# Merging the B and W products of a chunk's triangular solve, and projecting q by features, in a fused attention and expert layer

### What is the reference?

```python
# x (16, 2048, 1024) float32; 16 heads of 64; chunks of 64 rows
h = layernorm(x)
q, k, v = proj(h, Wq), proj(h, Wk), proj(h, Wv)
k = k / max(norm(k), 1e-12)                      # per head
def t_step(M, kv):                               # one row after another
    Mk = M @ k_t
    return M - alpha * outer(Mk, k_t) + beta * outer(v_t, k_t)
def chunk_step(M, qkv):                          # chunk by chunk
    scores = where(triu(1), -inf, q_i @ k_i.T / 8)
    out = softmax(scores) @ v_i + 0.1 * q_i @ M
    M = scan(t_step, M, (k_i, v_i))
    return M, out
x = x + concat(out) @ Wo.T
# second part: layernorm, and in each group of 16 rows an expert layer:
# every expert takes the row with its highest logit, relu(row @ f1 + bias) @ f2,
# and the result goes back to that row
x = x + experts(layernorm(x))
```

### What was edited?

B and W no longer have products and buffers of their own. A tile `bw` of 2048 columns holds [B | W] side by side, and one product per head and sequence, A(k-1) against both (128 columns), leaves the new B and A times the old W in a PSUM buffer of 2048 columns; the identity's products then add the old W to its half alone. The first product in each PSUM bank has the flag that clears the bank's accumulation. The eviction is split by heads: even ones by VectorE, odd ones by ScalarE. The last two factors stay separate (`factor4`, `factor5`). PSUM is cut anew: `psX` has 2048 columns, `psY` 1024, and the attention's output is accumulated in `psX`. q is projected with the weights as the stationary operand, so that its features come out on partitions, and its transposition and VectorE's copy of it go. The order of work on all engines is new, v has a fourth buffer.

```diff
-            def power_b(u, k):
-                s.wait_ge(s_pb, 4 * u + k)
-                s.copy(B[k][:], psX).then_inc(s_b, 1)
+            def odd_heads(u, k):                       # ScalarE
+                s.wait_ge(s_pbw, 4 * u + k)
+                s.copy(bw[k - 1][:, :].rearrange("p (b h c) -> p b h c", b=2, c=64)[:, :, 8:16, :],
+                       psX2.rearrange("p (h b c) -> p b h c", b=2, c=64)).then_inc(s_bwo, 1)
...
-                for kc in range(lo, hi):
-                    ins = t.matmul((psD0, psD1)[hf][:, :], xn_fm[i % 2][:, kc * 128:(kc + 1) * 128],
-                                   wq_sb[:, kc * 1024 + hf * 512:kc * 1024 + hf * 512 + 512],
-                                   start=(kc == 0), stop=(kc == 7))
+                for oc in range(lo, hi):               # q_part
+                    col = hf * 512 + oc * 128
+                    for kc in range(8):
+                        ins = t.matmul((psD0, psD1)[hf][:, oc * 128:oc * 128 + 128],
+                                       wq_sb[:, kc * 1024 + col:kc * 1024 + col + 128],
+                                       xn_fm[i % 2][:, kc * 128:(kc + 1) * 128],
+                                       start=(kc == 0), stop=(kc == 7))
...
+            def power_b_and_factor(u, k):
...
+                both = (bk[u % 3] if k == 1 else bw[k - 2])[:, :].rearrange("p (b x) -> p b x", b=2)
+                for h in range(NH):
+                    hr = hrow(h)
+                    for s in range(2):
+                        r, c = home(h, s, k - 1) * 64, home(h, s, k) * 64
+                        t.matmul(psX[c:c + 64, hr * 128:hr * 128 + 128], A[k - 1][r:r + 64, hr * 64:hr * 64 + 64],
+                                 both[r:r + 64, :, at(h, k - 1):at(h, k - 1) + 64],
+                                 start=(h // 2 % 4 == 0), stop=False, tile_position=(r, c), skip_group_check=True)
+                new = psX[:, :].rearrange("p (h b c) -> p h b c", b=2, c=64)
+                for q in range(2):
                     for par in range(2):
                         for half in range(2):
...
+                            ins = t.matmul(new[c:c + 64, hr:hr + 4, 1, :], ident_bf[r:r + 64, r:r + 64], old,
+                                           start=False, stop=True, tile_position=(r, c), skip_group_check=True)
+                ins.then_inc(s_pbw, 1)
...
+            def even_heads(u, k):                      # VectorE
+                v.wait_ge(s_pbw, 4 * u + k)
+                v.tensor_copy(bw[k - 1][:, :].rearrange("p (b h c) -> p b h c", b=2, c=64)[:, :, 0:8, :],
+                              psX1.rearrange("p (h b c) -> p b h c", b=2, c=64)).then_inc(s_bwe, 1)
```

More of the change, by code:

```diff
@@ L190, in phase_a @@
     s_ai = sem("s_ai")
[L191 to L194, removed]
+    s_pbw = sem("s_pbw")
+    s_bwo = sem("s_bwo")
+    s_bwe = sem("s_bwe")
+    s_pf4 = sem("s_pf4")
+    s_w4 = sem("s_w4")
+    s_pf5 = sem("s_pf5")
+    s_wf = sem("s_wf")
     s_ph = sem("s_ph")
@@ L238, in phase_a @@
         rk = sb(pa, "rk", [128, 16], F32)
-        q_tm = sb(pa, "q_tm", [128, 1024])
-        k_tm = [sb(pa, f"kt{b}", [128, 1024]) for b in range(3)]
+        bk = [sb(pa, f"bk{b}", [128, 2048]) for b in range(3)]
         k_fm = [sb(pa, f"kf{b}", [128, 1024]) for b in range(3)]
-        v_tm = [sb(pa, f"vt{b}", [128, 1024]) for b in range(3)]
+        v_tm = [sb(pa, f"vt{b}", [128, 1024]) for b in range(4)]
         g_sb = sb(pa, "g_sb", [128, 1024])
@@ L245, in phase_a @@
         AI5 = sb(pa, "AI5", [128, 1024])
-        B = [sb(pa, f"B{k}", [128, 1024]) for k in range(5)]
-        W = [sb(pa, f"W{k}", [128, 1024]) for k in range(2)]
+        bw = [sb(pa, f"bw{k}", [128, 2048]) for k in range(1, 5)]
+        W4 = sb(pa, "W4", [128, 1024])
         Wf = sb(pa, "Wf", [128, 1024])
@@ L260, in phase_a, with by_parity, parities @@
         psD1 = ps(pa, "psD1", [128, 512])
-        psXY = ps(pa, "psXY", [128, 2048])
-        psWW = ps(pa, "psW", [128, 1024])
-        psX, psY, psW = psXY[:, 0:1024], psXY[:, 1024:2048], psWW[:, :]
+        psX = ps(pa, "psX", [128, 2048])
+        psYY = ps(pa, "psY", [128, 1024])
+        psX1, psX2, psY = psX[:, 0:1024], psX[:, 1024:2048], psYY[:, :]
         psT = psD0[:, :].bitcast(BF16)
-        psT1 = psD1[:, :].bitcast(BF16)
-        gram_scores = psXY[:, :].rearrange("p (h b c) -> p h b c", b=2, c=64)
+        gram_scores = psX[:, :].rearrange("p (h b c) -> p h b c", b=2, c=64)
         ka_fm = [kaq[:, 0:1024] for kaq in kaq_fm]
         q_fm = [kaq[:, 1024:2048] for kaq in kaq_fm]
+        k_tm = [b[:, 1024:2048] for b in bk]
         def heads(ap):
             return ap.rearrange("p (h c) -> p h c", c=64)
+        def by_parity(ap):
+            return ap.rearrange("p (a b c) -> p b a c", a=8, b=2)
+        def parities(ap):
+            return ap.rearrange("p (b a c) -> p b a c", a=8, b=2)
         def by_mask(m):
@@ L354, in cast @@
                 g.dma_start(out=w_d[r:r + 64, c:c + 512], in_=w_h[r:r + 64, c:c + 512]).then_inc(s_cast, 16)
-            for i in range(0, NT + 3):
+            for i in range(-1, NT + 3):
                 u, e, j = i - 2, i - 3, i - 1
[L358 to L361, removed]
                 if 0 <= j < NT:
@@ L377, in pool @@
                                     ALU.mult).then_inc(s_ms, 1)
+                if 0 <= j < NT - 1:
+                    g.wait_ge(s_g, j + 1)
+                    g.tensor_tensor(heads(A[0][:, :]), heads(g_sb[:, :]), by_mask(mlo), ALU.mult).then_inc(s_mask, 1)
                 cast(u, 3)
[L379 to L382, removed]
                 cast(u, 4)
+                cast(u, 5)
+                if 0 <= j < NT - 1:
+                    g.tensor_tensor(by_parity(bk[j % 3][:, 0:1024]), parities(g_sb[:, :]),
+                                    mup[:, :].unsqueeze(1).unsqueeze(1).broadcast_to([128, 2, 8, 64]),
+                                    ALU.mult).then_inc(s_mask, 1)
+                cast(u, 6)
+                cast(u, 7)
+                if 0 <= j < NT:
+                    g.wait_ge(s_exp, j + 1)
+                    g.tensor_tensor(heads(PT[j % 2][:, :]), heads(PT[j % 2][:, :]), by_mask(mj), ALU.mult).then_inc(s_ptm, 1)
+                if i + 1 < NT:
+                    g.wait_ge(s_kraw, 2 * i + 4)
+                    g.tensor_tensor(sq_sb[:], kraw[:], kraw[:], ALU.mult).then_inc(s_sq, 1)
                 if 0 <= u < NT:
@@ L451, in act @@
                 solve = 0 <= u < NT - 1
-                attend = 0 <= u < NT
+                solved = 0 <= e < NT - 1
+                if solved:
+                    power_a(e, 3)
+                if 0 <= j < NT:
+                    q_half(j, 1)
+                if 0 <= u < NT:
+                    s.wait_ge(s_pg, u + 1)
+                    if u < NT - 1:
+                        s.copy(heads(g_sb[:, :]), gram_scores[:, :, 0, :]).then_inc(s_g, 1)
+                    if u > 1:
+                        s.wait_ge(s_pn, u - 1)
+                    s.activation(heads(PT[u % 2][:, :]), gram_scores[:, :, 1, :], AF.Exp, scale=0.125).then_inc(s_exp, 1)
+                if solved:
+                    power_a(e, 4)
+                    odd_heads(e, 4)
+                if i + 1 < NT:
+                    ln_second(i + 1)
+                if 0 <= e < NT:
+                    s.wait_ge(s_pden, e + 1)
+                    if e > 0:
+                        s.wait_ge(s_pn, e)
+                    s.activation(rden[:], psY, AF.Ln).then_inc(s_lden, 1)
+                if i + 1 < NT:
+                    normal(i + 1)
+                if solve:
+                    power_a(u, 1)
+                if proj:
+                    k_half(i, 0)
+                if solve:
+                    odd_heads(u, 1)
+                if proj:
+                    k_half(i, 1)
+                if 0 <= e < NT:
+                    s.wait_ge(s_lden, e + 1)
+                    s.activation(rden[:], rden[:], AF.Exp, scale=-1.0).then_inc(s_rec, 1)
+                if solve:
+                    odd_heads(u, 2)
+                if proj:
+                    v_half(i, 0)
+                if solve:
+                    power_a(u, 2)
                 if 0 <= e < NT:
@@ L569, in k_turn @@
                 t.wait_ge(s_ktm, i + 1)
-                t.wait_ge(s_q, 2 * i + 1)
+                if i + 1 < NT:
+                    t.wait_ge(s_xfm, i + 2)
+                else:
+                    t.wait_ge(s_q, 2 * i + 1)
                 for oc in range(8):
@@ L574, in k_turn @@
                 ins.then_inc(s_tk, 1)
[L576 to L580, removed]
             def wo_half(e, hf):
-                t.wait_ge(s_o, e + 1)
                 if hf == 0:
+                    t.wait_ge(s_o, e + 1)
                     t.wait_ge(s_kfm, min(e + 4, NT))
-                    if e + 3 >= NT:
-                        t.wait_ge(s_x1, 2 * (e - 1) + 1)
-                else:
-                    t.wait_ge(s_qfm, min(e + 4, NT))
-                    if e + 3 >= NT:
```

(199 more changed lines are left out.)

210 lines of the change are left out of this document (51 added, 159 removed).

### What did one profiled run look like?

The page is one execution under the profiler, slowest core; times in us unless marked ns, Lnnn a source line. Parts: engine busy times, 40 slices in busy tenths (PEclk is TensorE's granted clock), DMA queues, the critical chain, the costliest instruction groups (busy, mean ns, idle before and its releaser), DMA issues. The chain is left out here.

```text
span 1388.8 us, 67595 instructions; the slowest of 8 cores (1372.8 to 1388.8 us)
## 1 busy us (share of the span) xinstructions
PE 1155.0 (83%) x28876; PEld 698.0 (50%) x28876; DVE 827.1 (60%) x1186; ACT 844.3 (61%) x1274; POOL 668.2 (48%) x564
## 2 busy tenths in 40 slices
PE   1679989899899899898988898986677779887798
PEld 0245545555555555454554555554344466544665
DVE  2146655566555565555655555555577487795776
ACT  1166656556566566565655665654358776488775
POOL 3277666766667766677575676775311000011000
PEclk9799999999999999999999999997869799988999
DMA  9922222222222222222222222113233665651847
GB/s 160 153 44 45 55 42 47 55 47 43 53 48 53 50 43 53 44 50 51 46 49 44 50 51 43 35 30 76 46 112 118 178 220 176 206 187 62 287 131 236
DMA packets 75154, 122.05 MB, mean 88 GB/s; under 512 B 13408, under 2 KB 38000, under 8 KB 74864
## 3 DMA queue, kind: packets, MB, share of 16 engines
q1 hardware_dynamic: 48128, 92.30, 21.3%
q0 software_dynamic: 26736, 25.44, 14.0%
HBM read 117.93 MB, written 41.94 MB: 115 GB/s over the span
## 5 line engine op out<-in xcount | busy, mean ns | idle before, releaser
L881 DVE CAST W<-psW 128x1024 bf16<-128x1024 f32 x155 | 189.3, 1222 | 66.2 <-PE psW L686 65.9
L419 ACT CAST A<-psXY 128x1024 bf16<-128x1024 f32 x124 | 125.5, 1012 | 134.7 <-PE psXY L621 134.7
L423 ACT CAST B<-psXY 128x1024 bf16<-128x1024 f32 x124 | 125.9, 1015 | 57.1 <-PE psXY L621 56.8
L526 PE MATMUL psD<-wk_sb,xnf 128*128 128x512 bf16 x512 | 130.8, 390 | 28.9 <-DMA wv_sb<-wvT 13.6
L1154 POOL TENSOR_TENSOR psel<-permT_sb,gmask_sb 128x256 bf16<-128x256 bf16 x32 | 19.9, 621 | 255.1 <-DVE permT_sb L1386 219.0
L594 PE MATMUL psD<-wo_sb,o_fm 128*128 128x512 bf16 x512 | 130.5, 401 | 7.6 <-ACT o_fm L441 3.8
L561 PE MATMUL psD<-wq_sb,xnf 128*128 128x512 bf16 x512 | 128.3, 384 | 8.0 <-DMA wq_sb<-wqT 4.9
L536 PE MATMUL psD<-wv_sb,xnf 128*128 128x512 bf16 x512 | 130.4, 389 | 1.5 <-issue 1.5
L369 POOL TENSOR_TENSOR sq_sb<-kraw 128x1024 f32<-128x1024 f32 x32 | 60.6, 1894 | 128.2 <-ACT kraw L427 128.2
L1167 ACT CAST R<-P 128x1024 bf16<-128x1024 f32 (+1 forms) x128 | 110.1, 906 | 10.2 <-PE P L1246 8.1
L381 POOL TENSOR_TENSOR kt<-kraw,rk 128x1024 bf16<-128x1024 f32 x32 | 60.9, 1903 | 108.5 <-ACT rk L476 108.5
(11 more groups left out here) (149 smaller groups left out, 2668.3 us busy)
## 6 DMA issues: line engine op xcount, KB each, us to landing
out<-ring SPq DMA_DIRECT2D x64, 256.0 KB, 3.6
ring<-f1d SPq DMA_DIRECT2D x56, 256.0 KB, 4.0
ring<-f2d SPq DMA_DIRECT2D x56, 256.0 KB, 4.9
xy<-x SPq DMA_DIRECT2D x68, 128.0 KB, 2.5
f1d<-f1w POOLq DMA_DIRECT2D x128, 64.0 KB, 2.5
f2d<-f2w POOLq DMA_DIRECT2D x128, 64.0 KB, 2.5
x1d<-x1b SPq DMA_DIRECT2D x64, 128.0 KB, 2.1
xy<-x1d SPq DMA_DIRECT2D x32, 256.0 KB, 3.6
```

The source lines that it names most:

```text
L419: s.copy(A[k][:], src).then_inc(s_a, 1)
L423: s.copy(B[k][:], psX).then_inc(s_b, 1)
L526: ins = t.matmul((psD0, psD1)[hf][:, :], xn_fm[i % 2][:, kc * 128:(kc + 1) * 128], wk_sb[:, kc * 1024 + hf * 512:kc * 1024 + hf * 512 + 51 ...
L881: v.tensor_copy((Wf if k == 5 else W[k % 2])[:], psW[:, 0:1024]).then_inc(s_w, 1)
```

### What were the times without the change?

| | |
|---|---|
| median of 3 runs | 1389.99 us |
| profiled execution | 1390.4 us, span 1388.8 us on the slowest core |
| spans of the 8 cores | 1372.8 to 1388.8 us |
| TensorE matmuls, busy | 1155.0 us (83%), 28876 instructions |
| TensorE weight loads, busy | 698.0 us (50%) |
| ScalarE busy | 844.3 us (61%) |
| VectorE busy | 827.1 us (60%) |
| GpSimd busy | 668.2 us (48%) |

### What did the forecast say?

TensorE was taken to set the pace in the first part's tiles. About 1 us less work and half of 2.9 us waiting gave near 2.4 us a tile, 77 us over 32 tiles, taken as 52: 1338 us, range 1288 to 1378.

### Faster or slower?

New time over old: 0.9344, so faster.

The ratio to the kernel before is 0.9344 (95% interval 0.9313 to 0.9375), about 1298 us for 1389.45, a gain of 91 us. (The plain median of four runs, 1329.22 us, holds two in which one die had a lower clock; the two others took 1297.67 and 1301.02 us.)

What follows compares the result with a forecast made beforehand.

Steps and rivals of the forecast that it cites:

- The tenth of waiting: First part's tiles: TensorE waits 30 us in 300, some 2.9 us a tile, after close evictions; about half should go.
- The row it leaned on: Profile row with a 1.66 us wait ahead of a part of the values, read as a product closely following an eviction.
- The work saved: TensorE's work per tile: merged products and q without transposition together save about 1 us a tile.
- The merged product with the identity: Solve, four times a tile: near 0.8 us, against 0.91 us for a pair of B and W products.
- q's 64 products: q's projection by features: 64 products of 128 columns, about 3.5 us against 3.7 us; the 0.44 us transposition goes.
- The discount for new waits: Over 32 tiles: the 77 us gain is taken as 52 us, as part comes back as new waits.
- The feared side: Shared wide buffer released late twice a tile by 1.5 us: 96 us more against 32 saved, 1454 us; slower overall 0.10.

### Why was the prediction right on the side and in its range, and wrong on the cause?

- **Main cause.** TensorE ran out of instructions, which come to it in blocks of 256, about 124 products (each a matmul and a weight load) with what stands between them. Before, it stopped at the end of about every second block, mostly in the middle of a group of products: 58.5 us in 600 us, 2.85 us a tile, and 58.2 of the 58.5 us are pauses that end 1.2 to 1.6 us after the next block landed. After, 0.25 us a tile are left. That is 2.6 us of the 3.6 us by which a tile became shorter. Merging B and W halves the instructions of two products for the same columns: it takes 112 products from a tile, q by features adds 40, and 782 become 710. With the merged product alone taken apart again the kernel took 1369.04 us instead of about 1298, and the pauses went from 0.25 to 1.92 us a tile. The kernel before with nothing but paired products of the solve (654 a tile, same order, same evictions) took 1307.59 us.
- **The tenth of waiting was put down to evictions: this step failed.** The prediction read TensorE's idle time as products that follow an eviction closely, and half of it as what the new order would hide. The row it leaned on, 1.66 us ahead of ten products of the values, already spoke against it: the 22 other products of that group run before the gap, a group waits only at its start, and the gap ends 1.34 us after an instruction block landed. A better order of evictions was not needed: with paired products in the old order the pauses fell from 2.85 to 1.00 us a tile. The term was also too small, 1.45 us a tile for 2.6. In this term the right side and range are luck: the change happened to have fewer instructions, which the prediction didn't count.
- **The work saved came out in sum, by luck in the terms.** About 1 us a tile was forecast; the tile less its pauses went from 26.4 to 25.3 us. The merged product with the identity was taken at 0.8 us and takes 0.69, against 0.91 for the pair, so four of them save 0.9 us a tile and not 0.4. q's 64 products were taken at 3.5 us and take 4.0 (four times 0.99), more than the 3.7 us of before, so with 0.44 us for the transposition q saves 0.1 us and not 0.6. q by features alone, in the kernel before, gave 10 us (1378.02 us), 0.4 us a tile less its pauses. And the tile less its pauses is not work alone: paired products in the kernel before, with the same columns, took it from 26.4 to 25.4 us.
- **The discount for new waits was not needed.** 77 us were cut to 52 because part would come back. In the steady tiles nothing came back: TensorE's waits from 200 to 800 us fell from 63.7 to 14.2 us. At the ends something did: on core 4, whose span went from 1387.3 to 1298.3 us, the 30 tiles between the state additions are 106.8 us shorter, the start is 5.5 us longer (112.9 to 118.4 us) and the time from the last addition 12.3 us longer (399.9 to 412.2 us). The longer end is not seen on every core: on core 0 it is 402.7 us before and 404 after. On core 4 the granted clock of the last 450 us was 0.81, for 0.87 before.
- **The feared side**, a wide buffer released late twice a tile, did not come: after the change 50 waits of some 0.2 us ahead of the merged product, 11.6 us in 600, are most of what is left. What ends them is not shown.
- **What the new order adds** could not be run alone. The kernel after with the merged product taken apart is about 20 us below the kernel before, and 10 of that is what q by features gave there; the other 10 us, by difference, are layout and order together.

What stays open is why a block comes late when it does. If a pause is what a fixed time for a block exceeds the run time of the 124 products before it, then 3.7 to 4.3 us for a block reproduces the sum of pauses in each of the seven traces; that is an estimate from the timelines. Any 124 products in a row take TensorE at least 2.9 us after, in nine of ten places over 3.5 us; before, a quarter of the places are under 3.35 us and the shortest 1.6 us (pauses taken out). The records of the instruction queue show what such a time is made of. In the kernel before, with the ends of blocks set by the count at the pauses, the fetch of a block starts 1.6 us (median) after TensorE has begun the block ahead of it and never earlier than 0.7 us, takes 1.0 us, and the block's first instruction starts 1.2 us or more after it landed. So no more than the next block was under way there. Single blocks vary: some that ran 4.7 us were still followed by pauses of 0.7 to 2.4 us, and ahead of that 2.4 us the fetch had started 4.4 us after the block began. What makes a fetch start late isn't shown, and whether the data transfers that run beside delay it wasn't tried.

### What carries over to other kernels?

Before an idle time marked as issue is explained by a dependence, look in the timeline whether it cuts a group in two, count instructions from one such gap to the next, and compare the gaps' ends with the landings in the instruction queue: equal counts, and ends a steady time behind a landing, point to the supply of instructions. Where that is the limit, as before this change, a small product is paid by its two instructions and not only by its columns, and wider products with the same columns pay: some 71 us of this change's 91, and some 80 us in the old order. That small products set between dense ones do it too is not shown: about 1 us of dense work put between them changed nothing (1385.81 us). More instructions can be free or not: q's 40 more products cost no time before (1378.02 us), 144 more in all dense stretches after the change cost 62 us, about half of it as pauses.

### What did the runs show that was not expected?

- The supply of instructions alone can hold TensorE at less than 90% busy at a granted clock of 0.99: 58.5 us of pauses in 600 us, up to 3.2 us each, at distances of 123 to 126 products or multiples. The instruction queue carried only 236 packets of 16.4 KB and 1.2% of the transfer time, so its share does not show that it is the limit; the times of its landings do.
- In the kernel before, from 200 to 800 us, no block's first instruction started earlier than 1.18 us after the block had landed, and its fetch never started before TensorE had begun the block ahead of it.
- More instructions do not always pause more: 822 products a tile paused 2.76 us, 782 paused 2.85, and 854 in another order 1.58. So their number alone does not set the pauses.
- Cutting products of 512 columns into 128 costs about as much work as supply: the tile less its pauses grew by about 1.1 us for 144 more products, the pauses by 1.3 us.
